# Two runtime loops over batches written out as straight code in a four-block sequence kernel

## The chip, the cores and the metric

The kernel runs on one core of a Trainium2 chip. The metric is the device time of one execution in microseconds (us), less is better. It was measured in three executions; their median is 3825.53 us (3823.59 to 3826.68).

## The reference

The input is `x`, four batches of 2048 tokens with 256 features, float32. Four blocks follow one another, each added to its input and layer-normalised:

```python
x = L0_attn_x
x = _layernorm(x + _L0_attn_ref(x, ...))   # wave field: q, k, v, gate; long convolution per head
x = _layernorm(x + _L0_ffn_ref(x, ...))    # 16 experts' q, k, v mixed by a gate; causal attention
x = _layernorm(x + _L1_attn_ref(x, ...))   # selective scan, 512 channels x 16 states
x = _layernorm(x + _L1_ffn_ref(x, ...))    # 8 experts, top 2, on the first 512 tokens
```

What is computed does not change here. Nothing couples one batch to another in the first three blocks, so each layer works on one batch at a time.

## The kernel before

The program is a row of stages. A stage (`nc.Block()`) gives each of the five engines its own list of instructions, ordered by semaphores, and ends in a barrier of all engines. TensorE (PE), VectorE (DVE), ScalarE (ACT) and GpSimd (POOL) compute; all DMAs are issued by SyncE (SP).

**Layer 0** (`layer0`, L165). After a set-up stage (L207), a runtime loop `nc.Fori(0, BATCH)` at L360 runs four times over one copy of the code. A pass has five stages. `wave_branch` (L372) has two: the projections and the wave field. Its first stage (L387) does this:

- SP loads the batch's tokens, 2 MB, into `tok` (L390). Its address is worked out from the loop's register.
- POOL zeroes `dpad` (L395), waits for that load, and adds the output bias to all of `tok` in one instruction (L397).
- PE multiplies `xT`, which the pass before loaded, with the weights: eight units of eight 128x512 products, each kept by the profile as two records (L408). Unit 2 and later ones wait until DVE has read the banks of the unit two before.
- ACT makes the features of a unit (L420 to L424), DVE combines them (L441 to L450). Only DVE's L446 lets PE go on.

`head_mixture` (L570) has three: the expert products (L605), the attention (L806), and the output projection with its layer norm (L932), whose SP part stores each quarter of the result (L938, L941) and waits for the last store. Then `clear(outside)` (L57) lets POOL clear the semaphores (L60) and calls a barrier (L61). The loop's own code follows: every engine adds one to its register and runs a compare-and-branch, both shown at L360.

**Layer 1** (`layer1`, L1032). A set-up stage (L1049) and a first projection (L1111) come once. Then `nc.Fori(0, BATCH - 1)` at L1134 runs three times; each pass is a single stage (L1139) that scans batch `3 - it`, finishes it, and projects the next one, and ends in the same clear and barrier. The last batch's scan and output (L1175) stand behind the loop as code of their own, the expert layer (`experts`, L1842) after that. A scan begins with ACT's `da` for state 1 (L1621) and DVE's first `tensor_tensor_scan` (L1678), whose operands the stage before left ready.

In both loops most addresses are constants. The loop's variable enters only in the DRAM side of SP's loads and stores (L390, L810, L938, L941, L1817, L1828, L1832). Each is preceded by a FUSED_REGOPS and a MOVE on SP.

Of the kernel before, what the change touches and what calls it, by code (L numbers as in the profile page):

```python
# [15 lines left out]
BATCH, SEQ, D = 4, 2048, 256  # L16
# [17 lines left out]
def build_program(nc, t, out):  # L34
# [7 lines left out]
    with top:  # L42
# [103 lines left out]
        with nc.Block() as block:  # L146
# [3 lines left out]
            def _(pool):  # L150
# [6 lines left out]
                                   base=0, pattern=[[-1, P]], channel_multiplier=1).then_inc(c1, 1)  # L157

        layer0(nc, t, out, top, tile, sem, sems, clear, release, bank, ident, ones, half_pow, layer_norm, kpad, x2_dram,
               x2T_dram)  # L160
        layer1(nc, t, out, top, tile, sem, sems, clear, bank, ident, ones, layer_norm, x2_dram, x2T_dram,
               bc_dram)


def layer0(nc, t, out, top, tile, sem, sems, clear, release, bank, ident, ones, half_pow, layer_norm, kpad, x2_dram,  # L165
           x2T_dram):
    with ExitStack() as L:
# [189 lines left out]
        outside = set(sems)  # L357
        tok = tile(L, "tok", [P, TILES, D])
        ss, rs = tile(L, "ss", [P, TILES]), tile(L, "rs", [P, TILES])
        with nc.Fori(0, BATCH) as b:  # L360
            with ExitStack() as s:
                wave_branch(nc, t, b, s, tile, sem, bank, ident, tok, xT, wqkvg, bq, bg_half, bout, wout, toep,
                            cct, layer_norm, simn, half_pow, ss, rs)
            with ExitStack() as s:
                head_mixture(nc, t, b, s, tile, sem, bank, ident, half_pow, tok, xT, wmoh, wo, simn, gate_sig, causal,
                             ident_bf, ss, rs,
                             layer_norm, x2_dram, x2T_dram)
            clear(outside)
# [663 lines left out]
def layer1(nc, t, out, top, tile, sem, sems, clear, bank, ident, ones, layer_norm, x2_dram, x2T_dram, bc_dram):  # L1032
    with ExitStack() as L:
        kept = tile(L, "kept", [P, MOE_TOK // P, D])
        with ExitStack() as W:
# [13 lines left out]
            with nc.Block() as block:  # L1049
                @block.sync  # L1050
                def _(sp):
                    for dst, w in ((w_x_in, t["W_in"][:, 0:INNER]), (w_z, t["W_in"][:, INNER:2 * INNER]),
                                   (w_dt, t["W_dt"]), (w_x, t["W_x"])):
                        sp.dma_start(dst[:, :, :], w.rearrange("(k p) n -> p k n", p=P)).then_inc(ld, 16)
                    with nc.allow_non_contiguous_dma(reason="vectors, once"):
                        sp.dma_start(cw[:, :, :], t["conv_w"].rearrange("(m p) j -> p m j", p=P)).then_inc(ld, 16)
                        for dst, name in ((cb, "conv_b"), (bdt, "b_dt"), (dskip, "D")):
                            sp.dma_start(dst[:, :], t[name].rearrange("(m p) -> p m", p=P)).then_inc(ld, 16)
                    sp.dma_start(a_neg[:, :], t["A_log"].partition_broadcast(P)).then_inc(ld, 16)
                    for half in range(2):  # L1060
                        at = slice(half * HALF, (half + 1) * HALF)
                        sp.dma_start(xT[:, :, at], x2T_dram[BATCH - 1].rearrange("(k p) n -> p k n", p=P)[:, :, at])\
                          .then_inc(first_xT[half], 16)
# [18 lines left out]
            with ExitStack() as s:  # L1082
# [14 lines left out]
                def project(g, xT_ready, xT_parts, before=None):  # L1097
                    return projection(nc, tile, sem, bank, ident, xT, w_x_in, w_dt, w_x, cw, cb, bdt, a_neg, bc_dram, u, dt,
                                      dtu, b_cols, turned0, tok, da, h, hc, c_sb, halo, bc, late_rows, xT_ready, xT_parts, before)

                def scan(g):
                    return selective_scan(nc, sem, bank, ident, tok, u, dt, dtu, b_cols, turned0, skip, a_neg, bc_dram,
                                          kept, da, h, hc, c_sb, state, late_rows)

                def finish(g, b, ahead, scanned):
                    return output(nc, b, ahead, g, tile, sem, bank, ident, tok, xT, w_z, w_x_in, w_out, t["W_in"], t["W_out"],
                                  dt, dtu, turned0, x2_dram, x2T_dram, kept, layer_norm, out, scanned)
# [23 lines left out]
                            J.vector(dve)  # L1131
                clear(outside)

                with nc.Fori(0, BATCH - 1) as it:  # L1134
                    with ExitStack() as g:
                        S = scan(g)
                        O = finish(g, BATCH - 1 - it, BATCH - 2 - it, S)
                        J = project(g, O.xT_ready, 2, O)
                        with nc.Block() as block:  # L1139
                            @block.sync  # L1140
                            def _(sp):
                                S.sync(sp)
                                O.sync(sp)
                                J.sync(sp)
                                J.stored(sp)

                            @block.gpsimd
                            def _(pool):
                                S.gpsimd(pool)
                                J.gpsimd(pool)  # L1150
                                O.gpsimd(pool)

                            @block.tensor
                            def _(pe):
                                S.tensor(pe, O)
                                O.tensor(pe)
                                J.tensor(pe)

                            @block.scalar
                            def _(act):  # L1160
                                S.scalar(act, O)
                                O.scalar(act)
                                J.scalar(act)

                            @block.vector
                            def _(dve):
                                S.vector(dve)
                                O.vector(dve)
                                J.vector(dve)
                    clear(outside)  # L1170
# [944 lines left out]
```

## Time and profile before

| | |
|---|---|
| median of three runs | 3825.53 us (3823.59 to 3826.68) |
| the profiled execution | 3826.41 us, its span 3824.6 us |
| granted TensorE clock, mean | 0.952 |
| busy: PE, DVE, ACT, POOL | 87%, 72%, 52%, 40% of the span |
| instructions in the trace | 53572 |
| traffic of the two instruction queues | 166 packets (2.72 MB) and 116 packets (0.95 MB) |

The profile is one execution seen by the hardware profiler. Times count from the span's start. PE is the matmul side of TensorE and PEld its weight load; an engine's name with a q (SPq, POOLq, PEldq) means work of its instruction queue, such as semaphores, register operations and branches. A granted clock of 1 is TensorE's 2.4 GHz, 0.5 is 1.2 GHz.

### The profile page before, as it was taken

What the parts mean: (1) busy time and instruction counts of PE and PEld (TensorE: products, weight loads), DVE (VectorE), ACT (ScalarE), POOL (GpSimd) and SP (SyncE); (2) the same over time, 40 slices, a digit from 0 to 9 for tenths busy, and PEclk for the clock granted to TensorE, in tenths of its full rate; (3) what the DMA queues carried; (4) which work ended last, traced back from release to release, by engine and by line L of the source; (5) the groups of instructions that cost most, each with busy time, mean ns of one, the idle gap of its engine ahead of it and who ended that gap; (6) DMA issues with size and microseconds to landing.
All of it is one profiled execution on the core that took longest, in us unless ns stands there. A gap on an engine that the chain in (4) does not pass through costs nothing. (4 is left out here: it accounts for less than half of the span.)

```text
span 3824.6 us, 53572 instructions
## 1 busy us (share of the span) xinstructions
PE 3313.8 (87%) x19676; PEld 2568.7 (67%) x19676; DVE 2739.4 (72%) x4665; ACT 2004.8 (52%) x3249; POOL 1546.8 (40%) x765
## 2 busy tenths in 40 slices
PE   5898889998898889996988888888888888988877
PEld 2587747795687747793587754887548775488756
DVE  4676447654676457654799866999659996699958
ACT  3224222233223232332799726998259982599912
POOL 1100311021100401030299802999019990199915
PEclk9899899998999899997999999999999999999989
DMA  4000100001000100002011210112101121011130
GB/s 148 1 1 23 66 2 1 23 12 56 1 1 23 68 1 1 23 12 88 16 56 56 70 60 14 58 56 70 55 18 56 56 65 66 14 58 56 55 100 21
DMA packets 103562, 155.29 MB, mean 41 GB/s; under 512 B 15832, under 2 KB 54624, under 8 KB 101744
## 3 DMA queue, kind: packets, MB, share of 16 engines
q1 hardware_dynamic: 103280, 151.62, 12.3%
q8 instruction: 166, 2.72, 0.3%
q14 instruction: 116, 0.95, 0.1%
HBM read 124.81 MB, written 26.78 MB: 40 GB/s over the span
## 5 line engine op out<-in xcount | busy, mean ns | idle before, releaser
L1662 POOL TENSOR_TENSOR hc<-h,c_sb 128x1024 f32<-128x1024 f32 x344 | 812.6, 2392 | 472.8 <-DVE h L1678 465.0
L1678 DVE TENSOR_TENSOR_SCAN h<-da,state,PS 128x512 f32<-128x512 f32 x768 | 902.3, 1258 | 18.9 <-PE PS L1547 13.6
L1547 PE MATMUL PS<-ident,tok 128*128 128x128 f32 x4032 | 599.3, 281 | 144.3 <-DVE h L1678 95.5
L1547 PEld LDWEIGHTS PS<-ident,tok 128*128 128x128 f32 x4032 | 454.1, 142 | 229.7 <-DVE h L1678 170.0
L1621 ACT ACTIVATE da<-dt,a_neg 128x2048 f32<-128x2048 f32 x252 | 505.5, 2006 | 20.1 <-issue 10.2
L1614 ACT ACTIVATE tok<-dtu,b_cols 128x512 f32<-128x512 f32 x768 | 491.8, 722 | 0.0
L1662 POOL TENSOR_TENSOR kept<-h,c_sb 128x1024 f32<-128x1024 f32 x168 | 402.0, 2393 | 3.4 <-PE PS L1572 3.4
L731 DVE SCALAR_TENSOR_TENSOR acc<-PS,rw,acc 128x192 f32<-128x192 f32 x768 | 283.0, 413 | 138.0 <-PE PS L649 66.6
L1566 PE MATMUL PS<-ident,hc 128*128 128x128 f32 x2752 | 357.3, 273 | 11.0 <-ACT dtu L1632 7.3
L113 POOL TENSOR_TENSOR ln_rstd<-ln_var,eps_pow 128x4 f32<-128x4 f32 x50 | 56.1, 1122 | 703.3 <-DVE ln_var L106 479.2
L1566 PEld LDWEIGHTS PS<-ident,hc 128*128 128x128 f32 x2752 | 310.2, 141 | 18.8 <-ACT dtu L1632 9.2
L950 POOL TENSOR_TENSOR mix<-attn,rw 128x1024 f32<-128x1024 f32 x64 | 121.4, 1905 | 447.0 <-POOLq L806 389.6
L1678 DVE TENSOR_TENSOR_SCAN h<-da,PS 128x512 f32<-128x512 f32 x256 | 285.3, 1196 | 10.0 <-issue 8.2
L408 PE MATMUL PS<-xT,wqkvg 128*128 128x512 f32 x512 | 234.6, 621 | 57.1 <-issue 28.0
L649 PE MATMUL PS<-wmoh_hi,xhi 128*128 128x512 f32 x768 | 252.5, 410 | 12.8 <-POOL xlo L613 12.8
L649 PE MATMUL PS<-wmoh_lo,xhi 128*128 128x512 f32 x768 | 245.2, 401 | 0.0
L649 PE MATMUL PS<-wmoh_hi,xlo 128*128 128x512 f32 x768 | 244.8, 400 | 0.0
L613 POOL TENSOR_TENSOR xlo<-xT,xhi 128x256 fp32r<-128x256 f32 x64 | 47.3, 741 | 462.5 <-ACT xhi L755 462.5
L1279 PE MATMUL PS<-u,w_dt 128*128 128x512 f32 x512 | 224.5, 594 | 9.8 <-DVE dt L1460 9.8
L408 PEld LDWEIGHTS PS<-xT,wqkvg 128*128 128x128 f32 x512 | 101.3, 199 | 188.3 <-issue 177.8
L1279 PEld LDWEIGHTS PS<-u,w_dt 128*128 128x128 f32 x512 | 96.0, 190 | 131.5 <-issue 118.4
L1566 PE MATMUL PS<-ident,kept 128*128 128x128 f32 x1344 | 175.1, 273 | 6.6 <-ACT shared L1632 5.1
(281 smaller groups left out, 6219.2 us busy)
## 6 DMA issues: line engine op xcount, KB each, us to landing
c_sb<-bc_rows SPq DMA_DIRECT2D x256, 256.0 KB, 3.2
xT<-in_xT SPq DMA_DIRECT2D x5, 2048.0 KB, 7.6
tok<-in_x SPq DMA_DIRECT2D x4, 2048.0 KB, 9.9
x_after_layer<-tok SPq DMA_DIRECT2D x16, 512.0 KB, 2.9
xT_after_layer<-x2T_out SPq DMA_DIRECT2D x16, 512.0 KB, 2.7
tok<-x_after_layer SPq DMA_DIRECT2D x16, 512.0 KB, 5.4
out<-tok SPq DMA_DIRECT2D x16, 512.0 KB, 3.0
x2T<-xT_after_layer SPq DMA_DIRECT2D x12, 512.0 KB, 4.0
```

The source lines that it names most:

```text
L113: pool.tensor_tensor(rstd[:, w], var[:, w], eps_pow[:, w], ALU.pow).then_inc(rstd_ready, 1)
L408: last = pe.matmul(bank(4 * (u % 2) + kind), wqkvg[:, k, m * P:(m + 1) * P], xT[:, k, n * CHUNK:(n + 1) * CHUNK], start=(k == 0), stop=(k ...
L649: last = pe.matmul(bank(j), x[:, i % 2, k, :], wmoh[part][:, k, j * CHUNK:(j + 1) * CHUNK], start=(q == 0), stop=(q == len(passes) - 1))
L731: op = dve.scalar_tensor_tensor(acc[:, i % 2, e % 4, :], expert(e), rw[:, i, e:e + 1], acc[:, i % 2, e % 4, :], ALU.mult, ALU.add)
L950: pool.tensor_tensor(mix[:, i % 2, :, :], attn[:, i, :].unsqueeze(1).broadcast_to([P, EXPERTS, EHD]), rw[:, i, :].unsqueeze(2).broadcast_t ...
L1279: last = pe.matmul(bank(where + j)[0:rows, :], weights(k), u[:, k, n * CHUNK:(n + 1) * CHUNK], start=(k == 0), stop=(k == KI - 1))
L1547: op = pe.transpose(fill_bank(x)[:, c * P:(c + 1) * P], bt_at[s_ % 2][:, c, m * P:(m + 1) * P], ident[:, :])
L1566: op = pe.matmul(bank(Y + c)[:, m * P:(m + 1) * P], hc_at[(2 * s_ + j) % 3][:, i, c * P:(c + 1) * P], ident[:, :], start=(n == 0 and m == ...
L1614: act.activation(bt_at[s_ % 2][:, c, :], turned(q)[:, c, :], ACT.Copy, scale=b_cols[:, 4 * q + c, n:n + 1]).then_inc(pd, 1)
L1621: act.activation(da[:, s_ % 2, :, :], dt[:, :, span(q)], ACT.Exp, scale=a_neg[:, n:n + 1]).then_inc(dr, 1)
L1662: pool.tensor_tensor(hc_at[p % 3], h[:, s_ % 2, 2 * j:2 * j + 2, :], c_sb[:, s_ % 3, :].unsqueeze(1).broadcast_to([P, 2, CHUNK]), ALU.mult)\
L1678: dve.tensor_tensor_scan(h[:, s_ % 2, m, :], da[:, s_ % 2, m, :], fill_bank(("b", s_, m)), first, ALU.mult, ALU.add).then_inc(sd, 1)
```

## The change

Both `nc.Fori` become Python's `range`. The body is then emitted once for each pass: four copies of layer 0's five stages, three copies of layer 1's scan stage. The loop variable is a Python number, so every DRAM address is a constant. The clear and the barrier at the end of each pass stay.

```diff
-        with nc.Fori(0, BATCH) as b:
+        for b in range(BATCH):
             with ExitStack() as s:
                 wave_branch(nc, t, b, s, tile, sem, bank, ident, tok, xT, wqkvg, bq, bg_half, bout, wout, toep,
                             cct, layer_norm, simn, half_pow, ss, rs)
...
-                with nc.Fori(0, BATCH - 1) as it:
+                for it in range(BATCH - 1):
                     with ExitStack() as g:
                         S = scan(g)
                         O = finish(g, BATCH - 1 - it, BATCH - 2 - it, S)
```

## Rows read from the trace of the kernel before

**Rows 1.** The page: engines, instruction queues.

```profile
PE 3313.8 (87%) x19676; PEld 2568.7 (67%) x19676; DVE 2739.4 (72%) x4665; ACT 2004.8 (52%) x3249; POOL 1546.8 (40%) x765
...
q8 instruction: 166, 2.72, 0.3%
q14 instruction: 116, 0.95, 0.1%
```

**Rows 2.** The source lines of both loops: branches, ns min/median/max.

```profile
L360 ACTq COMPARE_BRANCH  x4: 40/45/45, 470.6 to 1750.7; - x4
L360 PEldq COMPARE_BRANCH  x4: 79/3684/3772, 470.7 to 1750.8; - x4
...
L1134 PEldq COMPARE_BRANCH  x3: 79/3388/3677, 2364.6 to 3334.3; - x3
```

**Rows 3.** Timeline around layer 0's first taken branch, 465.9 to 474.5: start, length, engine.

```profile
465.93 0.37 SPq L941 DMA_DIRECT2D xT_after_layer<-x2T_out  x1
470.87 1.80 POOL L395 MEMSET dpad<- 128x2048 f32 x1 [9.58 <-POOLq L61]
471.01 0.39 SPq L390 DMA_DIRECT2D tok<-in_x  x1
473.47 1.28 ACT L420 ACT_TABLE_LOAD   x1 [7.69 <-issue]
...
474.40 1.22 PE L408 MATMUL PS<-xT,wqkvg 128*128 128x512 f32 x1 [9.26 <-issue]
```

**Rows 4.** Windows by pass: length, engines' busy us, granted clock, DMA share, GB/s.

```profile
42.90:470.52 427.62, 382.75 (x2088) 298.54 (x2088) 254.38 (x726) 129.93 (x333) 68.29 (x48) 0.93 0.06 20
470.52:897.32 426.80, 381.59 (x2088) 298.00 (x2088) 251.35 (x726) 129.92 (x333) 68.28 (x48) 0.93 0.06 21
897.32:1323.96 426.64, 380.92 (x2088) 298.00 (x2088) 251.94 (x726) 129.93 (x333) 68.28 (x48) 0.93 0.06 21
1323.96:1750.61 426.65, 381.13 (x2088) 297.93 (x2088) 251.69 (x726) 129.93 (x333) 68.26 (x48) 0.93 0.06 21
1882.55:2364.42 481.87, 425.59 (x2728) 326.83 (x2728) 405.09 (x396) 359.85 (x466) 302.75 (x133) 0.98 0.17 52
2364.42:2849.25 484.83, 425.45 (x2728) 326.72 (x2728) 405.09 (x396) 359.87 (x466) 302.93 (x133) 0.98 0.17 51
2849.25:3334.12 484.87, 425.11 (x2728) 326.50 (x2728) 405.11 (x396) 359.85 (x466) 302.91 (x133) 0.98 0.17 51
```

**Rows 5.** Timeline: first scan after a taken branch of layer 1, and after the last.

```profile
2367.61 1.22 DVE L1678 TENSOR_TENSOR_SCAN h<-da,PS 128x512 f32<-128x512 f32 x1 [4.00 <-issue]
...
3334.34 1.22 DVE L1678 TENSOR_TENSOR_SCAN h<-da,PS 128x512 f32<-128x512 f32 x1 [1.03 <-PEq L61]
```

**Rows 6.** Timeline of POOL and DVE, first stage of passes 1 and 2.

```profile
51.39 8.84 POOL L397 TENSOR_TENSOR tok<-tok,bout 128x4096 f32<-128x4096 f32 x1 [6.61 <-DMA tok<-in_x]
480.85 8.85 POOL L397 TENSOR_TENSOR tok<-tok,bout 128x4096 f32<-128x4096 f32 x1 [8.17 <-DMA tok<-in_x]
...
55.34 5.44 DVE L441 SCALAR_TENSOR_TENSOR qf<-feat_tmp 128x512 f32<-128x512 f32 x1 [12.69 <-ACT feat_tmp L424]
487.76 2.48 DVE L441 SCALAR_TENSOR_TENSOR qf<-feat_tmp 128x512 f32<-128x512 f32 x1 [25.06 <-ACT feat_tmp L424]
```

**Rows 7.** Timeline of PE, first stage of passes 1 and 2.

```profile
43.09 15.98 PE L408 MATMUL PS<-xT,wqkvg 128*128 128x512 f32 x32 [21.91 <-PEq L207]
62.87 43.16 PE L408 MATMUL PS<-xT,wqkvg 128*128 128x512 f32 x96 [3.81 <-DVE dep L446]
...
474.40 17.08 PE L408 MATMUL PS<-xT,wqkvg 128*128 128x512 f32 x32 [9.26 <-issue]
492.34 41.47 PE L408 MATMUL PS<-xT,wqkvg 128*128 128x512 f32 x96 [0.85 <-DVE dep L446]
```

**Rows 8.** Windows: layer 0's projections of pass 1, and three stretches of low clock.

```profile
42.90:106.04 63.14, 59.15 (x128) 25.54 (x128) 28.23 (x43) 22.30 (x36) 10.65 (x2) 0.97 0.10 34
...
64.21:67.63 3.42, 3.42 (x5) 1.35 (x4) 2.67 (x5) 0.00 (x0) 0.00 (x0) 0.50 0.00 0
460.16:480.64 20.48, 10.07 (x24) 5.69 (x25) 2.47 (x8) 3.67 (x5) 2.93 (x2) 0.50 0.61 208
310.00:323.60 13.60, 8.39 (x28) 5.94 (x29) 5.03 (x19) 3.96 (x13) 0.00 (x0) 0.50 0.43 154
```

## The prediction

> **What bounds the kernel now.** The page says that PE is busy 87% of the span and no other engine more than 72% [rows 1]. The change touches none of that work, only the seams between passes, so the shares say little and the seams have to be read one by one. I read the source lines of the two loops first, then the timeline at a seam, then the passes as windows, and then the first stage behind a seam of layer 0.
>
> A compare-and-branch takes 45 ns on ACT, but on PE its median is 3684 ns at L360 and 3388 ns at L1134, with a minimum of 79 ns [rows 2]. Seven ran per engine, four in layer 0 and three in layer 1; the last of each loop falls through, and those are the two of 79 ns. So five are taken: three in layer 0, two in layer 1. The first shows what a taken one does: POOL restarts at 470.87 and SP at 471.01, but ACT at 473.47 and PE at 474.40, both with idle time put down to "issue", that is to nothing but their own queue [rows 3]. On ACT the branch is short and the next instruction is late; on PE the branch itself is long. Either way some 3 to 3.7 us pass before code runs from a target far back. The page's two instruction queues are what such code comes by [rows 1].
>
> The trace holds its own comparison. Pass 1 of each loop is entered from straight code. I took as windows the time from one release of the closing barrier (L61) to the next. Layer 1: 481.87 us for pass 1, 484.83 and 484.87 for the two entered by a branch [rows 4]. Layer 0: 427.62 for pass 1, but 426.80, 426.64 and 426.65 for those entered by a branch [rows 4]. In layer 0 the pass without the branch is the longer one. That is what the forecast turns on.
>
> **The change, part by part.**
>
> *Layer 1, two taken branches removed.* After a taken one the first scan starts at 2367.61, 3.19 us after the release at 2364.42; after the one that falls through at 3334.34, 0.22 after 3334.12 [rows 4, 5]. The scans are queued on DVE behind this one and everything else of the pass behind the scans, so the delay goes through. Pass 1 is the same code entered straight: (484.83 - 481.87) + (484.87 - 481.87) = 5.96 us. The fallen-through compare and its addition cost the last scan 0.1 us. Term: -6.1. Bounds: 2 x 2.9 and 2 x 3.3 (the two ways of reading the same gap), so -5.8 to -6.6.
>
> *Layer 0, three taken branches removed.* PE would start some 3.7 us earlier (470.7 rather than 474.40). Who uses that? PE does two units and then waits for DVE's L446 of unit 0. DVE's first L441 starts when ACT is done, yet it takes 2.48 us in pass 2 and 5.44 in pass 1, both times until about half a us after POOL's bias add has ended: 51.39 + 8.84 = 60.23 against 60.78, and 489.70 against 490.24 [rows 6]. So DVE's first result is set by POOL, POOL by the load of `tok`, and the load by SP, which the branch hardly delays. In pass 2 PE did its 32 records in 17.08 us and then waited 0.85; in pass 1 it did them in 15.98, waited 3.81, and the other 96 took 43.16 instead of 41.47, since the clock fell to 0.50 for 3.42 us after that wait [rows 7, 8]. The earlier start is turned into a longer wait, and the wait costs 1.7 us of clock.
>
> What is left is the load: `tok` landed late enough that POOL's add began 10.33 us after the release in pass 2 (480.85 - 470.52) and 8.49 in pass 1 (51.39 - 42.90) [rows 4, 6]. The instruction queues' packets share the DMA engines with the load; with no refetch at the seam I take the short value. So a written-out pass should end its projections like pass 1, 63.14 us after the release [rows 8], where PE's last of the 96 ended 63.29 us after it in pass 2 (492.34 + 41.47 - 470.52) [rows 4, 7]; passes 3 and 4, with the same rows shifted, ended 0.3 to 0.5 later still. Gain: 0.2 to 0.7 a pass, I take 0.4, in sum -1.3.
>
> Behind the projections pass 1 was the slower one: 427.62 - 63.14 = 364.5, against 426.80 - 63.29 = 363.5 in pass 2. No instruction there differs; what differs is where the low stretches of the clock fall. Shifted passes will land somewhere between these two, which costs 0 to 1.4 a pass; I take the middle, 0.65, in sum +1.9. SP's register work before the last store of a pass (a FUSED_REGOPS and a MOVE) goes too; it stands on the path, as the barrier waits for that store [rows 3]. I estimate 0.1 for each of four passes and 0.1 for the last fallen-through branch: -0.5. Term for layer 0: -1.3 + 1.9 - 0.5, about +0.1. Bounds: at worst every pass is pass 1 (427.62), +0.8 + 1.0 + 1.0 - 0.5 = +2.3; at best rival 1 below.
>
> *Added: seven bodies of code instead of two.* The instructions executed are the same, and their code is already brought in as it runs: the two instruction queues moved 3.67 MB in 282 packets [rows 1] for 53572 instructions in the trace, some 68 bytes for each one executed, though two thirds of them are repeats of a loop's body. A longer program moves no more, only from other addresses. PE's long waits on "issue" are the three seams at L408; the two passes of layer 1 agree within 0.04 us, so straight code does not stall now. Cost 0; if that cover fails, it is rival 4. ACT's table load at L420 lies in a wait for PE of some 9 us in pass 1, so it costs nothing whether it goes or stays.
>
> **The sum.** -6.1 + 0.1 = -6.0 us. From the profiled execution's 3826.41 that gives 3820.4; the median of the runs is 0.9 lower, which would give 3819.5. I forecast 3820.0, 0.14% under the median. About 0.2%, 7.65 us, is what a measurement of this kernel can tell from no change, so this is "the same".
>
> The Trainium skill, "Advanced Engine Details and Errata", section Control Flow Timing, puts a compare-and-branch at about 108 ns. By it all five would be worth 0.5 us and the time 3825.9. The rows of 3388 to 3772 ns contradict it for a target far back and agree with it for branches that fall through (79 ns). "Runtime: NRT & Kernel Launch", section Instruction fetch mechanics, says that a taken branch to a target outside the current two pages forces a fetch before execution goes on; by that rule, the trace agrees.
>
> **The rivals.**
>
> 1. *The clock holds.* PE's wait for DVE is shorter than in pass 1, since PE is still cold when it starts (17.08 rather than 15.98 for its 32 records), and the clock does not fall. Then each pass of layer 0 keeps the 1.7 us, and the later stretches stay as in pass 2: -6.1 - 3 x (0.4 + 1.7) - 0.5 = -12.9, and with one pass in three falling back -11: 3815. For it: waits of 0.85 cost nothing [rows 7]. Against: the wait would be some 19.9 - 17.5 = 2.4 us, nearer to 3.81 than to 0.85.
> 2. *The whole branch comes back.* If DVE's long L441 were not tied to POOL, all 3 x 3.7 us would be gained: -6.1 - 11.1 = -17.2, 3809. Against it stand two coincidences within 0.05 us and the length of pass 1.
> 3. *Slower: the clock falls for long.* The wait behind unit 1 could put the clock low not for 3.42 us but for 13.60, as it is at 310.00 [rows 8]. At half speed 10.2 more low microseconds cost 5.1 in each of three passes: -6.0 + 15.3 = +9.3, 3835. It decides from 7 low microseconds a pass on, where the gain of layer 1 is used up (3 x 2.0). For it: the seam now has 20.48 us of low clock in one piece [rows 8]. Against: pass 1 had the longer wait and fell for 3.42 only.
> 4. *It doesn't do what it says.* Copies of a stage are new code each, and their first instructions may be as late as a branch target. Then nothing moves: 3825.5. Against: the first scan behind the loop is new code too, and came 0.22 us after the release [rows 5].
>
> **How the numbers follow.** The forecast case gets 0.60, with its own range 3817 to 3824 (layer 1 within 0.5, layer 0 from -2.5 to +2.3, one us for the spread of runs). Rival 1 gets 0.23, rival 2 0.04, rival 3 0.05, rival 4 0.08. The range takes in rival 1 and most of rival 4: 3812 to 3827. Left out are rivals 2 and 3 and the tails, some 0.15. Faster by over 7.65 us (under 3817.9): most of rival 1, rival 2 and a twelfth of the forecast case, 0.30. Slower: rival 3, 0.05. The same: 0.65.
>
> **What the profile after would show.** No compare-and-branch at L360 and L1134; the first scan of each pass 0.1 to 0.2 us behind the barrier; the passes of layer 1 at 481.8 to 481.9. In layer 0 PE's first L408 0.2 us behind the barrier in all passes, DVE's first L441 at 4 to 5.5 us instead of 2.5, PE's wait before unit 2 at 2 to 4 us instead of 0.85, and low clock a few us after it; `tok` landed about 8 us after its issue in each pass; passes of 426 to 427.5. I would be wrong if a pass of layer 1 stayed at 484 (the copies stall), if L441 no longer ended with POOL's add, or if `tok` still took 10 us, which would cost 1.8 more in each pass.

## The result and the profile after

The changed kernel takes 3819.92 us in the median of 20 runs (3816.18 to 3826.12), the kernel before, run beside it, 3826.26 us (3823.36 to 3829.27). The ratio is 0.9984 with a 95% interval of 0.9977 to 0.9991: 6.3 us less, within what was called the same. The forecast was 3820.0.

The profiled execution has a span of 3816.7 us, 7.9 us less than before. The windows from one release of the barrier to the next, as in [rows 4]:

```profile
42.86:469.11 426.25, 381.55 (x2088) 298.02 (x2088) 254.89 (x726) 129.72 (x333) 68.22 (x48) 0.94 0.06 21
469.11:897.52 428.41, 381.98 (x2088) 298.07 (x2088) 254.17 (x726) 128.44 (x332) 68.23 (x48) 0.93 0.06 20
897.52:1325.88 428.36, 384.22 (x2088) 299.08 (x2088) 253.52 (x726) 128.42 (x332) 68.21 (x48) 0.92 0.06 20
1325.88:1751.21 425.33, 380.08 (x2088) 296.63 (x2088) 255.72 (x726) 128.55 (x332) 68.22 (x48) 0.94 0.06 21
1882.45:2363.69 481.24, 424.79 (x2728) 326.38 (x2728) 405.20 (x396) 359.81 (x466) 302.76 (x133) 0.98 0.16 52
2363.69:2844.90 481.21, 424.81 (x2728) 326.42 (x2728) 405.07 (x396) 359.80 (x466) 302.83 (x133) 0.98 0.16 52
2844.90:3326.16 481.26, 424.86 (x2728) 326.41 (x2728) 405.10 (x396) 359.81 (x466) 302.84 (x133) 0.98 0.16 52
```

The first column is a pass's length. Layer 1's three passes now agree within 0.05 us; their sum fell from 1451.57 to 1443.71, by 7.9 us, as much as the spans differ. Layer 0's four passes sum to 1708.35, against 1707.72 before: nothing came of three removed branches. (The 0.6 us more are balanced by 0.7 less between the two loops.) And its passes, four copies of one code, differ by 3 us, where three of them had agreed within 0.2 before.

The timeline at the first seam of layer 0, with [rows 3, 6, 7] as the counterpart. Columns are start, length, engine, line:

```profile
469.12 0.37 SPq L390 DMA_DIRECT2D tok<-in_x  x1
469.13 1.80 POOL L395 MEMSET dpad<- 128x2048 f32 x1 [9.08 <-POOLq L61]
469.17 15.63 PE L408 MATMUL PS<-xT,wqkvg 128*128 128x512 f32 x32 [5.26 <-PEq L61]
477.32 8.85 POOL L397 TENSOR_TENSOR tok<-tok,bout 128x4096 f32<-128x4096 f32 x1 [6.39 <-DMA tok<-in_x]
...
481.43 5.30 DVE L441 SCALAR_TENSOR_TENSOR qf<-feat_tmp 128x512 f32<-128x512 f32 x1 [19.96 <-ACT feat_tmp L424]
...
488.81 3.91 PE L408 MATMUL PS<-xT,wqkvg 128*128 128x512 f32 x5 [4.01 <-DVE dep L446]
```

PE starts with the others, 0.06 us behind the release at 469.11, and its idle time is no longer put to "issue" but to the barrier. It then reaches unit 2 at 488.81, 19.7 us after the release, where pass 2 before had 21.8 (492.34 - 470.52). These 2.1 us do not come from PE's 3.8 us of earlier start. POOL's add begins 8.21 us after the release (477.32 - 469.11), before 10.33, and that is 2.1 us too: the load of `tok` was issued 0.5 earlier and landed faster. DVE's L441 takes 5.30 us, until 486.73, half a us after POOL's add ends at 486.17, so PE's wait before unit 2 grew from 0.85 to 4.01. PE's own two units helped it grow: they took 15.63 us instead of 17.08, as PE ran at 1.2 GHz only for their first 3.4 us, before for 6.2. Then the clock falls (window: length, then busy us by engine, and the granted clock third from the end):

```profile
489.57:492.98 3.41, 3.41 (x5) 1.33 (x4) 3.24 (x5) 0.00 (x0) 0.00 (x0) 0.50 0.01 2
```

At 1.2 instead of 2.4 GHz these 3.41 us cost 1.7 us: PE's other 96 records take 43.16 us, before 41.47. In layer 1 the first scan of pass 2 stands 0.06 us behind the release at 2363.69, where it stood 3.19 behind [rows 4, 5]:

```profile
2363.72 2.00 ACT L1621 ACTIVATE da<-dt,a_neg 128x2048 f32<-128x2048 f32 x1 [1.95 <-PEq L61]
2363.75 1.22 DVE L1678 TENSOR_TENSOR_SCAN h<-da,PS 128x512 f32<-128x512 f32 x1 [0.86 <-PEq L61]
```

The instruction queues, from the page of after, against [rows 1]:

```profile
q8 instruction: 157, 2.57, 0.3%
q14 instruction: 102, 0.84, 0.1%
```

These are 23 packets fewer, with seven bodies of code instead of two: straight code costs no more to bring in. That the 23 are what was loaded again at the five taken branches is likely, but not shown.

### The profile page after: what moved, and what is told of

Its sections match the earlier page's. It is cut to its first block and busy times, and to the rows that moved or that the text cites. A ratio compares the mean times of both kernels' runs of the same rounds, so it can differ in the third digit from the quotient of the medians.

```text
span 3816.7 us, 53336 instructions
## 1 busy us (share of the span) xinstructions
PE 3315.1 (87%) x19676; PEld 2568.6 (67%) x19676; DVE 2748.4 (72%) x4665; ACT 2000.0 (52%) x3246; POOL 1546.3 (41%) x765
## 5 line engine op out<-in xcount | busy, mean ns | idle before, releaser
L408 PE MATMUL PS<-xT,wqkvg 128*128 128x512 f32 x512 | 236.9, 626 | 55.6 <-PEq L207 21.8
L408 PEld LDWEIGHTS PS<-xT,wqkvg 128*128 128x128 f32 x512 | 102.3, 202 | 188.2 <-issue 168.6
```

The costliest lines, as they stand in the source:

```text
L408: last = pe.matmul(bank(4 * (u % 2) + kind), wqkvg[:, k, m * P:(m + 1) * P], xT[:, k, n * CHUNK:(n + 1) * CHUNK], start=(k == 0), stop=(k ...
```

## The experiments

Each ran on the same chip as the kernel before. Where kernels did not share their runs of before, they are compared by their ratios to it.

**One loop at a time.** In `e1_only_layer1` only L1134 becomes a `range`, in `e2_only_layer0` only L360.

> Only layer 1's loop is written out, layer 0 keeps its loop. Theory (a taken branch of layer 1 delays the whole pass by 3.0 to 3.6 us, one of layer 0 is covered by the wait for POOL's bias add): the whole gain comes from here, 6 to 7.5 us less than before, 3819 to 3820. Rival (all five seams are alike): two fifths of the 6.3 us, so 2.5 us less, 3823.7.

> Only layer 0's loop is written out. Theory: PE starts 3.8 us earlier in passes 2 to 4, waits 3 to 5 us instead of about 1 before unit 2, and loses the clock once after it; the time stays within 2 us of before, 3824 to 3828. Rival (all five seams are alike): 3.8 us less than before. Second rival (the earlier start comes back whole): 11 us less, 3815.

Measured: layer 1 alone 3822.07 against 3830.52 us, 0.9981 (0.9971 to 0.9992), 8.5 us less, somewhat over the 6 to 7.5 expected; layer 0 alone 3829.13, 0.9997 (0.9988 to 1.0006). Alike seams would have given 2.5 us to layer 1, which its interval (3.1 to 11.1 us less) leaves out. The time of layer 0 alone does not decide by itself: its interval reaches 4.6 us less and so holds the rival's 3.8; it leaves out only the 11. The windows decide, in each case layer 0's four passes as one row and layer 1's three as another; first `e1_only_layer1`:

```profile
43.63:1753.37 1709.74, 1527.55 (x8352) 1192.72 (x8352) 1009.71 (x2904) 519.77 (x1332) 273.17 (x192) 0.93 0.06 21
1885.45:3330.34 1444.89, 1275.50 (x8184) 979.83 (x8184) 1215.41 (x1188) 1079.94 (x1398) 908.76 (x399) 0.98 0.17 52
```

and `e2_only_layer0`:

```profile
43.81:1754.88 1711.07, 1531.05 (x8352) 1193.06 (x8352) 1015.87 (x2904) 516.05 (x1329) 273.16 (x192) 0.93 0.06 20
1885.23:3336.85 1451.62, 1275.88 (x8184) 979.54 (x8184) 1215.38 (x1188) 1079.91 (x1398) 908.76 (x399) 0.98 0.17 51
```

Layer 1 follows its own loop: 1444.9 written out, 1451.6 as a loop. Layer 0 stays at 1710 to 1711 either way; each of the two profiles has one pass of 430 in it, the one with the loop too, so single passes scatter by some 3 us.

**Is it the branch, or the code behind it?** `e3_hinted` keeps both loops:

```diff
-        with nc.Fori(0, BATCH) as b:
+        with nc.Fori(0, BATCH, hint_back_edge=True) as b:
...
-                with nc.Fori(0, BATCH - 1) as it:
+                with nc.Fori(0, BATCH - 1, hint_back_edge=True) as it:
```

> Both loops stay, each with a hint at the top of a pass that names the loop's start as the target of its closing branch. Theory (what is late behind a taken branch is its target's code): PE's compare-and-branch falls from 3.4 to 3.8 us to well under 1, the first scan of layer 1's passes 2 and 3 comes under 0.6 us behind the barrier, and the time is that of the straight code plus at most 1 us, 3820 to 3821.5. Rival (taking a branch, or starting a pass with registers, costs the time itself): the branches stay at 3.4 to 3.8 us and the time at 3826.

Measured: 3830.2 against 3830.52 us, ratio 1.0 (0.9991 to 1.0009). The time missed what the theory expected, yet one of its two signs in the trace is there, PE's short branch, and the other nearly: the first scan of layer 1's passes 2 and 3 comes 0.77 and 0.75 us behind the barrier, not under 0.6, but no longer 3.2 to 3.4. PE's branches (ns, min/median/max) and the first scan of pass 2, whose barrier let go at 2377.31:

```profile
L360 PEldq COMPARE_BRANCH  x4: 87/430/486, 473.4 to 1763.6; - x4
...
L1134 PEldq COMPARE_BRANCH  x3: 88/363/383, 2377.5 to 3342.6; - x3
...
2378.08 1.22 DVE L1678 TENSOR_TENSOR_SCAN h<-da,PS 128x512 f32<-128x512 f32 x1 [1.57 <-PEq L61]
```

A taken branch whose target was named in time takes 0.4 us on PE instead of 3.4 to 3.8 [rows 2]. So the branch as such is cheap and its target's code was late. The Trainium skill, "Runtime: NRT & Kernel Launch", section Instruction fetch mechanics, says that a taken branch to code outside the window held waits for a fetch of it. By that rule, the trace agrees. Why then no gain? Layer 0's windows of the same kernel, in the one run that was profiled:

```profile
43.71:473.22 429.51, 384.63 (x2088) 299.12 (x2088) 254.02 (x726) 129.76 (x333) 68.23 (x48) 0.93 0.06 20
473.22:903.32 430.10, 384.50 (x2088) 299.17 (x2088) 253.98 (x726) 129.71 (x333) 68.24 (x48) 0.92 0.06 20
903.32:1333.37 430.05, 384.51 (x2088) 299.12 (x2088) 254.05 (x726) 129.72 (x333) 68.20 (x48) 0.92 0.06 20
1333.37:1763.41 430.04, 384.61 (x2088) 299.05 (x2088) 253.99 (x726) 129.74 (x333) 68.23 (x48) 0.92 0.06 20
```

All four passes take 430, some three more than before, which is more than layer 1 gave (1447.1 against 1451.6). Two thirds of it lie in the projections: in pass 2 PE starts 0.84 us behind the release and reaches unit 2 after 21.2 us, 0.7 earlier than before, but then the clock is low for 6.8 us, and PE's other 96 records take 44.35 us instead of 41.47. So in this run the earlier start cost more than it brought. It is not the typical run, though: at 3837.8 us it was the slowest of eleven (3824.96 to 3837.8), 7.6 over their median. And its first pass, which no branch precedes, is as long as the others. Why the median gained nothing is thus not shown.

To see whether only layer 0 stands in the way, `e11_hint_layer1` hints L1134 alone.

> Only layer 1's loop is hinted, all else as before. Theory: its two taken branches shrink from 3.2 us to 0.8 us behind the barrier, nothing else moves: 4.5 to 6.5 us less than before. Rival: no change.

Measured: 3823.89 against 3826.91 us, 0.9994 (0.9985 to 1.0003): 3 us less in the median, short of the 4.5 to 6.5 expected, and by the interval (from 5.7 less to 1.1 more) neither these nor the rival, no change, are ruled out. In its profile layer 1 takes 1447.2 us, 4.4 less than before. Its third pass is 1.4 us longer than the second (483.29 against 481.90); the two part in the projection, where their low stretches of clock lie at other places.

**What covers layer 0's seams?** The theory names POOL's one long add. `e4_noadd_loop` and `e5_noadd_straight` leave it out of the loop kernel and of the changed one:

```diff
-            pool.tensor_tensor(tok[:, :, :], tok[:, :, :], bout[:, :].unsqueeze(1).broadcast_to([P, TILES, D]),
-                               ALU.add)
```

> Loops as before, but POOL's bias add to the tokens in layer 0 (L397) is left out, so the bias of the first block's output projection is missing. Theory: DVE's first L441 takes 0.69 us instead of 2.5 to 5.4, PE never waits 3.8 us in pass 1, the clock does not fall behind it: 1.5 to 3 us a pass where the hold was 5.4 (pass 1) and 1 to 1.5 in the other three, so 3817 to 3822. It is the base for the next run.

> The changed kernel with the same bias add left out. Theory: with POOL's hold gone nothing covers layer 0's seams, so writing out the loops is now worth the full 3 x 3.5 us there besides 6 to 7.5 in layer 1: 15 to 19 us less than the loop kernel without the add. Rival (the earlier start of PE is lost to the clock or to the load, not to POOL's hold): again 4 to 8 us less than it, as with the add.

Measured, against 3828.49 us: 3819.51 with loops, 0.9978 (0.9968 to 0.9988), and 3791.77 straight, 0.9908 (0.9891 to 0.9924). With the add gone the change is worth 27.7 us, over four times as much, and well over the 15 to 19 expected; the last section returns to this. DVE and PE of the straight one at the seam at 465.22 (L439 is L441 of before, L406 is L408, two lines being gone):

```profile
477.55 0.69 DVE L439 SCALAR_TENSOR_TENSOR qf<-feat_tmp 128x512 f32<-128x512 f32 x1 [19.98 <-ACT feat_tmp L422]
...
465.27 34.96 PE L406 MATMUL PS<-xT,wqkvg 128*128 128x512 f32 x77 [5.27 <-PEq L61]
```

DVE's instruction takes 0.69 us instead of 5.30, and PE runs through unit 2 without a wait. In the profiles layer 0 goes from 1694.05 (loops) to 1679.97 (straight), 14.1 us or 4.7 for each of three seams (5.0 by passes 2 to 4 alone), and layer 1 from 1451.61 to 1443.83. These add up to 21.9; the medians differ by more, since the profiled loop run, 3813.66 us, was its fastest.

**Can the add stay?** First in eight pieces of two token tiles, free to run one after the other (`e6_slices_loop`, `e7_slices_straight`):

```diff
-            pool.tensor_tensor(tok[:, :, :], tok[:, :, :], bout[:, :].unsqueeze(1).broadcast_to([P, TILES, D]),
-                               ALU.add)
+            for i in range(0, TILES, 2):
+                pool.tensor_tensor(tok[:, i:i + 2, :], tok[:, i:i + 2, :],
+                                   bout[:, :].unsqueeze(1).broadcast_to([P, 2, D]), ALU.add)
```

> Loops as before, the bias add in eight instructions of two token tiles each (same work, about 1.1 us a piece) instead of one of 8.8 us. Theory: POOL holds DVE only for a piece at a time; L441 ends 1 us late at most; pass 1 gains 3 to 5 us, the others 0.5 to 1.5: 3818 to 3822. Rival (DVE waits until POOL has no add left, however it is cut): no change, 3826.

> The changed kernel with the bias add in eight pieces. Theory: DVE's first result comes 12.5 to 14 us behind the barrier instead of 17 to 18.5, PE's wait before unit 2 goes and with it the fall of the clock: 3 to 5 us a pass in four passes less than the changed kernel, 3800 to 3808. Rival: no change against it, 3820. Second rival (pieces collide with every DVE instruction of the first units and delay them by more in sum): 3815 to 3825.

Measured, against the same 3828.49 us: 3821.88 with loops, 0.9983 (0.9973 to 0.9992), and 3806.75 straight, 0.9945 (0.9929 to 0.9962). The rivals of no change fall, and so does the one of 3815 to 3825: cutting the add helps, and writing out the loops is now worth 15.1 us. It doesn't help fully, as DVE in pass 2 of the straight one shows (L442 is L441 of before):

```profile
477.71 1.70 DVE L442 SCALAR_TENSOR_TENSOR qf<-feat_tmp 128x512 f32<-128x512 f32 x1 [20.59 <-ACT feat_tmp L425]
479.34 1.75 DVE L443 SCALAR_TENSOR_TENSOR qf<-feat_tmp 128x512 f32<-128x512 f32 x1
481.16 1.60 DVE L445 SCALAR_TENSOR_TENSOR qg<-feat_tmp,qf 128x512 f32<-128x512 f32 x1
482.68 0.74 DVE L447 SCALAR_TENSOR_TENSOR dep<-PS,bq,qf 128x512 f32<-128x512 f32 x1
```

POOL's pieces fill the time from 472.71 to 483.89 without a gap. Each of the three DVE instructions with two inputs in SBUF takes 1.6 to 1.75 us instead of 0.69, and the pieces beside them 1.71 instead of 1.27. The fourth, with one operand in PSUM, isn't held, though a piece runs beside it. The Trainium skill, "SBUF — State Buffer", section "SBUF: two separate sides", calls the port pair that the two engines share an exclusive lock, held for a whole instruction by whichever starts first: a GpSimd operation, or a DVE operation with two SBUF inputs if the GpSimd one reads SBUF. By that rule, the trace agrees on who is held and who isn't. It isn't quite a lock for the whole of both, as a DVE instruction and a piece take turns in 1.71 us, less than 1.27 + 0.69.

So the pieces have to be put where DVE is idle. In `e8_paced_straight`, `e9_paced_loop` and `e10_paced_hinted` each piece waits for one more unit of DVE:

```diff
-            pool.tensor_tensor(tok[:, :, :], tok[:, :, :], bout[:, :].unsqueeze(1).broadcast_to([P, TILES, D]),
-                               ALU.add)
+            for u, (i, n) in enumerate([(0, 3), (3, 3), (6, 3), (9, 3), (12, 2), (14, 2)]):
+                pool.wait_ge(used, u + 1)
+                pool.tensor_tensor(tok[:, i:i + n, :], tok[:, i:i + n, :],
+                                   bout[:, :].unsqueeze(1).broadcast_to([P, n, D]), ALU.add)
```

> The changed kernel with the bias add in six pieces, each waiting until DVE has finished one more unit (two or three token tiles, 1.4 to 2 us, in the 3.8 us in which DVE waits for PE). Nothing is left out. Theory (it is POOL's hold of DVE in the first units that covers layer 0's seams): as fast as the straight kernel without the add, 3789 to 3797. Rival (the add costs its time wherever it stands): as with the eight free pieces, 3805 to 3809.

> The same paced add, both loops kept. Theory: as the loop kernel without the add, 3816 to 3822, and 20 to 28 us above the straight one with the same add: there writing out the loops is worth three to four times what it was worth with the add in one piece. Rival: the two differ by 4 to 8 us only.

> The same paced add, both loops kept and hinted. With the add in one piece the hint took the branches down to 0.4 us and still gained nothing, because each pass of layer 0 grew to 430 us. Theory (there too the earlier start ran into POOL's hold and a fall of the clock): without the hold the hinted loops come within 6 us of the straight code, 3793 to 3801. Rival (a hint costs what it saves): within 4 us of the plain loops with the paced add, 3814 to 3822.

Measured, against 3826.91 us: straight 3796.20, 0.9924 (0.9909 to 0.9939); plain loops 3815.63, 0.9972 (0.9962 to 0.9983), 0.4 below the 3816 to 3822 expected; hinted loops 3804.44, 0.9936 (0.9921 to 0.9951). The straight one, with nothing left out, is the fastest full kernel of the study, 30.7 us under before; its interval lies wholly below that of the change alone. POOL and DVE of it at the seam at 464.37:

```profile
479.58 1.90 POOL L399 TENSOR_TENSOR tok<-tok,bout 128x768 f32<-128x768 f32 x1 [13.38 <-DVE dep L448]
486.01 1.80 POOL L399 TENSOR_TENSOR tok<-tok,bout 128x768 f32<-128x768 f32 x1 [4.54 <-DVE dep_late L448]
...
476.70 0.69 DVE L443 SCALAR_TENSOR_TENSOR qf<-feat_tmp 128x512 f32<-128x512 f32 x1 [19.97 <-ACT feat_tmp L426]
```

Writing out the loops is worth 19.4 us here, against 6.3 with the add in one piece, a little under the 20 to 28 expected. The profiles split it into 13.5 in layer 0 (1697.19 to 1683.65) and 6.5 in layer 1 (1451.60 to 1445.11). The hint, of no use with the long add, now brings 11.2 us in the median (3815.63 to 3804.44). The median misses the 3793 to 3801 expected: it stays 8.2 above the straight code, not within 6. But it stands for no run. The four are two pairs, 3797.92 and 3799.00 at a mean clock of 0.958 to 0.959, and 3809.87 and 3810.69 at 0.952; the first pair is where the theory put it. What parts the pairs was not tried, and only a run of the slower pair was profiled.

## Why the prediction was right

- *Layer 1, -6.1.* Right in place, small by 0.6 to 1.8 us: the two seams went from 3.19 and 3.41 us behind the barrier to 0.06, and the three passes gave 7.9 in the profile and 6.7 in `e1_only_layer1`. Beyond the seams each pass, the first too, became 0.3 to 0.6 us shorter, mostly in the projection, where the low stretch of the clock came 0.7 to 1.1 us earlier against PE's work; that this is the reason was not tried. It was not in the sum, which put the passes at 481.8 to 481.9 (measured 481.2), and with it both profiles exceed the bound of -6.6.
- *Layer 0, +0.1.* Measured +0.6. The mechanism was as put: DVE tied to POOL's add, PE's wait grown (4.01, 3.09 and 4.93 us in passes 2 to 4, forecast 2 to 4), the clock fallen after it (for 3.4 us in three passes, 6.8 in the third). The load of `tok` took the short value, 8.1 us in the median instead of 9.9; it gave 2.1 us at unit 2 of pass 2, and the clock took 1.7 of it. The hold is shown by taking it away: without it layer 0's seams are worth 14 us.
- *Its terms were partly luck.* From the release to the end of the projections passes 2 to 4 took 62.86, 64.01 and 63.66 us, before 63.29, 63.83 and 63.58: 0.2 less in sum, where the term said 1.3 (pass 3 had the longer low clock, in pass 4 the load took 9.0 us). Behind the projections they took 2.2 us more, where the +1.9 and the -0.5 together said 1.4. Pass 1, which the change was to leave alone but for 0.1, got 1.4 us shorter and made up for both. The passes came out at 425.3 to 428.4, not within 426 to 427.5.
- *The later stretches, +1.9.* This was a middle between two cases. Pass 2 is long in part for a reason that the prediction did not have. Its last store landed 5.4 us after its issue, where the last store of the other three passes, and of all four before, took 3.6 to 3.7, and the barrier waits for it: 1.8 us. Why it was late is not known. The row of L941 in the profile after:

```profile
DMA to landing us min/median/max: 2.7/2.7/5.4
```

- *More code, 0.* Right: fewer instruction packets, no late first instruction in any new copy. ACT's table load at L420 went in passes 2 to 4 (one instead of four), without effect on the time as ACT waits for PE there. Two slips carry nothing: three times 0.4 is 1.2 and not 1.3, and repeats of a body are 0.6 of the engines' instructions by [rows 1, 4], not two thirds.
- *Rival 1 (the clock holds)* did not come: it fell in every pass. In pass 2 the wait was put at 19.9 - 17.5 = 2.4 us; it was 19.70 - 15.69 = 4.01, as PE, idle for 5.3 us before the stage where it had been for 9.3, was at 1.2 GHz for 3.4 us and not for 6.2. *Rival 2 (all of the branch comes back)* is what happens without the add, and more. *Rival 3 (low for long)* did not happen in the changed kernel as a whole, but the profiled run of `e3_hinted`, with passes of 430, is a mild form of it. *Rival 4* is refuted.
- The Trainium skill's 108 ns for a compare-and-branch ("Advanced Engine Details and Errata", Control Flow Timing) fit no taken branch of PE, neither before (3388 to 3772 ns) nor with a hint (363 to 486 ns). The other engines' records read 40 to 74 ns, taken or not [rows 2 for ACT]; on ACT and DVE the delay stands behind the branch.

## What to carry to other kernels

Where the body's start has to be loaded again a loop's taken branch costs an engine some 3 to 4 us, here PE, ACT and DVE; POOL and SP went on within half a us. But only the engine that everyone waits for next makes it count: follow each engine from the seam to its first wait for another. If a long instruction elsewhere, here an 8.8 us add on GpSimd that holds VectorE, ends later than the branch, cut it and place the pieces behind the other engine's work first; then writing out the loop pays three times as much in this kernel. Compare a loop's first pass, which is entered straight, with the others: it is a forecast of the written-out code that costs nothing, here good to about 1 us a pass.

## What the runs showed of the hardware that was not expected

The same instructions with the clock's low stretches at other places can cost up to 3 us in a pass of 426. Passes 3 and 4 after, whose last stores landed alike, take 428.36 at a clock of 0.92 and 425.33 at 0.94, and PE is busy for 384.22 and 380.08 us with the same records. The runs spread with it: 10 us between the fastest and slowest of the changed kernel's 20, 6 for the kernel before beside it. That the change widens the spread isn't shown, as the kernel before spread by 13 us in the 24 runs beside `e1_only_layer1`. The changed kernel's runs by mean granted clock (from the list of runs):

```
clock   runs   us, lowest to highest
0.951     5    3822.68 to 3826.12
0.952     5    3819.53 to 3822.43
0.953     5    3817.88 to 3820.31
0.954     4    3816.18 to 3817.22
0.955     1    3816.47
```

A thousandth of the mean clock goes with about 2.4 us, by a straight line through the 20. It is a correlation; what sets the clock's low stretches in one run or another was not tried. Nor was it settled why the hinted kernel's first pass, which no branch precedes, takes 429.5 us: its low stretch behind unit 1 is 6.8 us long instead of 3.4, as in a few passes of other kernels.

And with no hold and no branch the seams of layer 0 gave 4.7 us each, more than the 3.8 of the branch. The clock is part of it. Windows behind the barrier of pass 2, first `e4_noadd_loop` (barrier at 464.48):

```profile
464.48:474.50 10.02, 6.03 (x7) 2.53 (x8) 0.00 (x0) 1.28 (x1) 1.80 (x1) 0.50 0.70 217
```

and `e5_noadd_straight` (barrier at 465.22):

```profile
465.22:468.60 3.38, 3.33 (x4) 1.51 (x5) 0.00 (x0) 0.00 (x0) 1.80 (x1) 0.50 0.62 174
468.80:475.30 6.50, 6.50 (x17) 2.91 (x16) 0.00 (x0) 1.21 (x3) 0.00 (x0) 1.00 0.67 221
```

PE worked 6.0 us at 1.2 GHz before the clock rose in the loop, and 3.3 us in the straight code, where it had been idle for 5.3 us instead of 9.3. Half of the difference, some 1.3 us, is time. With the branch's 3.8 that makes 5.1, near the 4.7 to 5.0 of the profiles.
